# A decoder layer in 16 pipelined tiles: the order of output projection, x1's transposes and cross scores on TensorE

**Profile.** The page is one execution under the profiler, slowest core; times in us unless marked ns, Lnnn a source line. Parts: engine busy times, 40 slices in busy tenths (PEclk is TensorE's granted clock), DMA queues, the critical chain, the costliest instruction groups (busy, mean ns, idle before and its releaser), DMA issues.

```text
span 492.0 us, 11624 instructions
## 1 busy us (share of the span) xinstructions
PE 365.5 (74%) x3714; PEld 288.8 (59%) x3714; DVE 301.2 (61%) x1029; ACT 238.1 (48%) x589; POOL 192.4 (39%) x293
## 2 busy tenths in 40 slices
PE   2568778999899899899898888776621999996000
PEld 1456467777777677777776666554410888874000
DVE  3244444687687687787787766545450567775483
ACT  2023156557657557656665765672110444442254
POOL 6211111135334435334323422654220366666363
PEclk9878799999999999999999999775555899999555
DMA  7653543443547744434442221100013344441843
GB/s 198 192 155 87 128 89 98 120 114 89 130 111 247 219 114 104 125 98 109 108 109 46 66 52 48 33 23 22 22 45 101 110 145 147 137 142 59 252 146 114
DMA packets 97050, 54.81 MB, mean 111 GB/s; under 512 B 71006, under 2 KB 91871, under 8 KB 96736
## 3 DMA queue, kind: packets, MB, share of 16 engines
q1 hardware_dynamic: 93584, 45.61, 35.3%
q0 software_dynamic: 3408, 8.46, 4.9%
HBM read 31.82 MB, written 23.15 MB: 112 GB/s over the span
## 4 chain that ended last, share of the span: by engine, by line
issue 31%; PE 30%; POOL 18%; DMA 7%; ACT 5%; DVE 5%; SPq 2%; POOLq 0%; ACTq 0%
POOL d_rows L912 4%; PE SS L418 4%; DMA xT_in<-xT_dram 4%; PE X L707 3%; PE SS L419 2%; PE SS L420 2%; PE SS L683 2%; POOL x2s L897 2%; PE SS L549 2%; POOL qk_g L891 2%; POOL rstdx L918 1%; DVE m_pad L1012 1%; POOL x1b L907 1%; POOL rstd L904 1%; POOL xT_lo L884 1%
## 5 line engine op out<-in xcount | busy, mean ns | idle before, releaser
L732 ACT ACTIVATE arena<-SS 128x512 f32<-128x512 f32 x64 | 34.2, 590 | 31.1 <-PE SS L549 31.1
L979 POOL DMA_INDIRECT d_y<-y_sb,dest x39 | 38.1, 978 | 27.7 <-POOL dest L974 18.2
L1012 DVE TENSOR_REDUCE m_pad<-SS 128x4 f32<-128x512 f32 x64 | 39.7, 682 | 5.1 <-PE SS L450 4.7
L904 POOL TENSOR_TENSOR rstd<-ve,neg_half 128x1 f32<-128x1 f32 x16 | 8.8, 551 | 79.7 <-DVE nm L1070 79.7
L725 ACT ACTIVATE ex<-SS 128x512 f32<-128x512 f32 x64 | 34.6, 600 | 10.5 <-PE SS L603 10.5
L418 PE MATMUL X<-wqkv_hi,xT_hi 128*128 128x512 f32 (+1 forms) x64 | 24.7, 385 | 13.9 <-DVE wqkv_lo L1130 9.6
L1001 DVE TENSOR_SCALAR ex<-ex,ex_top 128x512 f32<-128x512 f32 x64 | 30.4, 535 | 1.6 <-ACT ex L725 1.6
L463 PE MATMUL X<-ex,v2w 128*32 128x128 f32 x512 | 20.8, 296 | 11.4 <-DVE ex L1001 11.4
L912 POOL DMA_INDIRECT d_rows<-x,pos_i x16 | 17.0, 1060 | 30.8 <-DVE pos_i L1098 30.7
L418 PE MATMUL SS<-wgu_hi,xbT_hi 128*128 x78 | 26.8, 344 | 1.2 <-issue 0.4
L713 ACT ACTIVATE xbT_hi<-SS 128x256 fp32r<-128x256 f32 x39 | 15.0, 384 | 26.3 <-PE SS L683 25.9
(11 more groups left out here) (225 smaller groups left out, 1130.9 us busy)
## 6 DMA issues: line engine op xcount, KB each, us to landing
d_qkv<-arena SPq DMA_DIRECT2D x16, 512.0 KB, 3.8
arena<-d_qkv SPq DMA_DIRECT2D x16, 512.0 KB
xb<-d_rows SPq DMA_DIRECT2D x39, 130.0 KB
arena<-d_y SPq DMA_DIRECT2D x16, 256.0 KB, 6.0
xT_in<-xT_dram SPq DMA_DIRECT2D x16, 128.0 KB, 3.3
x_in<-x_dram SPq DMA_DIRECT2D x16, 128.0 KB, 2.6
ctxT_in<-ctxT_dram SPq DMA_DIRECT2D x16, 128.0 KB, 2.0
d_attn<-attn_g SPq DMA_DIRECT2D x16, 128.0 KB, 1.8
```

What stands on the lines that cost most here:

```text
L732: nc.scalar.activation(p_s[:, b], SS[b][:], ACT.Exp, scale=SCALE).then_inc(p_exped, 1)
L979: nc.gpsimd.indirect_dma_start(d_y, bass.IndirectOffsetOnAxis(ap=dest[n % NDEST][:], axis=0), y_sb[n % NY][:], None, bounds_check=TRASH - ...
L1012: nc.vector.tensor_reduce(m_pad[:, b, T8:T8 + 4], SS[b][:].rearrange("p (i s) -> p i s", i=4), AX, ALU.max).then_inc(s_maxed, 1)
```

**Old kernel.**

| what | value |
|---|---|
| time, median of 3 runs | 492.37 us |
| the profiled execution's own time / its span | 493.75 us / 492.0 us |
| TensorE (PE) busy | 365.5 us, 74% |
| VectorE (DVE) busy | 301.2 us, 61% |
| ScalarE (ACT) busy | 238.1 us, 48% |
| GpSimd (POOL) busy | 192.4 us, 39% |
| PE busy in 17.9 us of full steps, 213.4 to 231.3 us | 16.66 us, clock 1.00 |
| PE busy in 20 us near the last steps, 340 to 360 us | 9.55 us, clock 0.50 |

**Computes.**

```python
x = _layernorm(x + attn(x, wq, wk, wv, wo))
# cross-attention
scores = jnp.clip(einsum('bhsd,bhtd->bhst', q, k) / scale, -50., 50.)
scores = jnp.clip(jnp.where(attend, scores, -10000.), -50., 50.)
probs = softmax(scores)
ctx = einsum('bhst,bhtd->bhsd', probs, v) -> (B, S, H)
delta = rs * (ctx @ Wo.T + bo)
delta = (delta - mu) / sqrt(var + eps) * ln_gamma + ln_beta
x = _layernorm(x + delta)
x = _layernorm(x + moe(x))      # top 2 of 8 experts
```

**Patch.** Four things. (1) On TensorE the cross scores (tC) move behind the cross output projection (tD) and x1's transposes (tB); on ScalarE the copy of x1's transposes moves ahead of the first cross exponential. (2) The row maxima of the self scores are transposed into bank X3 instead of X0, and the waits that X0 asked for are changed to fit: the transposes of the cross values no longer wait for the maxima to be read (`corrected`). (3) The bias of the cross output projection, held as a high and a low half, came by two matmuls with a rounded identity matrix; it now comes by one matmul of a matrix of ones with `bo_rows`, whose row 0 is the high half and whose row 1 the low half. (4) `bo_rows` is made once, by two more instructions of VectorE ahead of step 1, and the copy that made the rounded identity goes.

```diff
 # TensorE, step(j)
                 if tQ is not None:
                     pe.wait_ge(s_maxed, NB * tQ + NB)
-                    if tB is not None:
-                        pe.wait_ge(attnT_out, tB + 1)
+                    if tA is not None:
+                        pe.wait_ge(avT_out, tA + 1)
                     else:
-                        hold(pe, attn_g_out, count(j, 2))
-                        hold(pe, corrected, tQ)
-                    nc.tensor.transpose(X[0][:, 0:P], m_pad[:].rearrange("p b r -> p (b r)"), ident[:]
+                        pe.wait_ge(v_out, tN + 1)
+                    nc.tensor.transpose(X[3][:, 0:P], m_pad[:].rearrange("p b r -> p (b r)"), ident[:]
                                         ).then_inc(mT_done, 1)
...
                 if tD is not None:
                     pe.wait_ge(ctxn_done, tD + 1)
-                    if tQ is not None:
-                        pe.wait_ge(corrected, tQ + 1)
-                    elif tB is not None:
+                    if tB is not None:
                         pe.wait_ge(attnT_out, tB + 1)
...
-                if tC is not None:
-                    pe.wait_ge(kT_out, tC + 1)
-                    pe.wait_ge(qT_out, tC + 1)
-                    if tQ is not None:
-                        pe.wait_ge(p_exped, NB * tQ + NB)
-                    hold(pe, exp_done, SG * tC)
-                    (the 16 matmuls of the cross scores)
                 if tD is not None:
                     pe.wait_ge(ctxnT_out, tD + 1)
...
                     for c in range(KC):
                         nc.tensor.matmul(X[3][:, 0:D], ctxnT[:, c], wo2_sb[:, c], start=(c == 0), stop=False)
-                    nc.tensor.matmul(X[3][:, 0:D], ident_r[:], bo_hi[:], start=False, stop=False)
-                    nc.tensor.matmul(X[3][:, 0:D], ident_r[:], bo_lo[:], start=False, stop=True).then_inc(wo2_done, 1)
+                    nc.tensor.matmul(X[3][:, 0:D], ones_r[:], bo_rows[:], start=False, stop=True).then_inc(wo2_done, 1)
                 if tB is not None:
                     pe.wait_ge(x1_done, tB + 1)
...
                     for c in range(KC):
                         ins = nc.tensor.transpose(X[0][:, P * c:P * c + P], x1[:, P * c:P * c + P], ident[:])
                     ins.then_inc(x1T_done, 1)
+                if tC is not None:
+                    (the same waits and the 16 matmuls of the cross scores)
+                if tB is not None:
                     pe.wait_ge(x1T_out, tB + 1)
 # ScalarE, step(j)
-                if tC is not None:
-                    exp(0)
-                    exp(1)
                 if tB is not None:
                     act.wait_ge(x1T_done, tB + 1)
                     hold(act, q2_done, tB)
                     copy(flat(x1T[:]), X[0][:, 0:D]).then_inc(x1T_out, 1)
                 if tC is not None:
+                    exp(0)
+                    exp(1)
                     exp(2)
                     exp(3)
 # VectorE, step(j)
                     nc.vector.tensor_tensor(corr_r[:].rearrange("p (i s) -> p i s", i=4),
-                                            X[0][:, 0:P].unsqueeze(1).to_broadcast([P, 4, P]),
+                                            X[3][:, 0:P].unsqueeze(1).to_broadcast([P, 4, P]),
 # VectorE, once
+            nc.vector.tensor_scalar(bo_row[:], bo_hi[:].bitcast(F32), ident[:, 0:1], None, ALU.mult).then_inc(c_bo_lo, 1)
+            dve.wait_ge(c_bo_lo, 2)
+            nc.vector.scalar_tensor_tensor(bo_rows[:], bo_lo[:], ident[:, 1:2], bo_row[:], ALU.mult, ALU.add
+                                           ).then_inc(c_bo_lo, 1)
```

More of the change, by code:

```diff
@@ L88, in decoder_layer @@
         bo_hi = sb("bo_hi", [P, D], F32R)
-        bo_lo = sb("bo_lo", [P, D], F32R)
+        bo_lo = sb("bo_lo", [P, D])
+        bo_row = sb("bo_row", [P, D])
+        bo_rows = sb("bo_rows", [P, D], F32R)
         bet_sb = sb("bet_sb", [P, D])
@@ L98, in decoder_layer @@
         ident = sb("ident", [P, P])
-        ident_r = sb("ident_r", [P, P], F32R)
         ones = sb("ones", [P, P])
@@ L494, in step @@
                         pe.wait_ge(attn_g_out, count(j, 2))
-                        pe.wait_ge(corrected, count(j, 1))
                     for c in range(KC):
@@ L580, in step @@
                         pe.wait_ge(ctxnT_out, tD + 1)
+                    elif tB is not None:
+                        pe.wait_ge(attnT_out, tB + 1)
+                        hold(pe, x1T_out, tB)
                     else:
-                        pe.wait_ge(corrected, tQ + 1)
+                        hold(pe, attn_g_out, tA)
                     for s in range(SG):
@@ L594, in step @@
                                      ).then_inc(cum_done, 1)
+                if tD is not None:
+                    pe.wait_ge(ctxnT_out, tD + 1)
+                    if tP is not None:
+                        pe.wait_ge(qTs_out, tP + 1)
+                    elif tA is not None:
+                        pe.wait_ge(avT_out, tA + 1)
+                    hold(pe, lnx_step, 3 * tD)
+                    for c in range(KC):
+                        nc.tensor.matmul(X[3][:, 0:D], ctxnT[:, c], wo2_sb[:, c], start=(c == 0), stop=False)
+                    nc.tensor.matmul(X[3][:, 0:D], ones_r[:], bo_rows[:], start=False, stop=True).then_inc(wo2_done, 1)
+                if tB is not None:
+                    pe.wait_ge(x1_done, tB + 1)
+                    if tA is not None:
+                        pe.wait_ge(attn_g_out, tA + 1)
+                    else:
+                        pe.wait_ge(ctxnT_out, tD + 1)
+                    for c in range(KC):
+                        ins = nc.tensor.transpose(X[0][:, P * c:P * c + P], x1[:, P * c:P * c + P], ident[:])
+                    ins.then_inc(x1T_done, 1)
                 if tC is not None:
@@ L656, in _ @@
             pe.wait_ge(c_v1, 3)
-            pe.wait_ge(c_mats, 3)
-            pe.wait_ge(c_bo_hi, 1)
-            pe.wait_ge(c_bo_lo, 1)
+            pe.wait_ge(c_mats, 2)
+            pe.wait_ge(c_bo_lo, 3)
             step(5)
@@ L812, in _ @@
             copy(wqkv_hi[:], wqkv_in).then_inc(wqkv_hid, 1)
-            act.wait_ge(c_ident, 1)
-            copy(ident_r[:], ident[:]).then_inc(c_mats, 1)
             act.wait_ge(c_ones, 1)
@@ L1172, in _ @@
             nc.vector.tensor_tensor(bo_lo[:], bo_all[:], bo_hi[:].bitcast(F32), ALU.subtract).then_inc(c_bo_lo, 1)
+            dve.wait_ge(c_ident, 1)
+            nc.vector.tensor_scalar(bo_row[:], bo_hi[:].bitcast(F32), ident[:, 0:1], None, ALU.mult).then_inc(c_bo_lo, 1)
+            dve.wait_ge(c_bo_lo, 2)
+            nc.vector.scalar_tensor_tensor(bo_rows[:], bo_lo[:], ident[:, 1:2], bo_row[:], ALU.mult, ALU.add
+                                           ).then_inc(c_bo_lo, 1)
             step(1)
```

**Effect.** The edit saved 2.5% of the run time.

The kernel takes 480.84 us, the median of 4 runs (480.54 to 482.41), against 493.0 us for the kernel before in 4 runs (492.35 to 493.8): a ratio of 0.9747 with a 95% interval of 0.9721 to 0.9772. The profiled execution took 480.82 us, with a span of 479.0 us.

What follows compares the result with a forecast made beforehand. TensorE's in-order work and waits were taken to bound the pipelined steps, with clips and scatters limiting the gain; about 1.0 us in each of fourteen steps, 12.5 us in all, took 492.4 to 479.9 us, predicted as 480.0 us, range 475.5 to 486.5.

Steps and rivals of the forecast that it cites:

- Three waits and a matmul lie on TensorE's path: Full pipelined step: TensorE waits of 0.28, 0.50 and 0.47 us and a 0.29 us bias matmul go, together 1.54 us.
- Only part stays, since clips and scatters hold the step: Full step: scatters end at 243.13 us, clips at 247.12 us; TensorE, 1.5 us earlier, still waits for the last clip.
- 1.0 us of a step remains: Full step: of the 1.54 us taken off TensorE's path, an estimated 1.0 us stays as gain.
- Fourteen steps gain: Steps with stages tB, tC and tD together: fourteen gain, the first and last less, 12.5 us in all.
- Later exponentials hold up the clips: Cross exponentials: delay clips and cross values 0.3 us beyond the gain in 14 steps, about 496.5 us; slower: chance 0.06.

**Why the prediction held, and which of its terms did not.**

The main cause of the gain is TensorE's new order: the cross output projection and x1's transposes now fill the wait of 0.50 us before the cross scores, and the cross scores fill the wait of 0.47 us before the cross queries. With the order alone the kernel took 484.27 us where the kernel before took 493.98 us in the same comparison, and a full step fell from 17.94 to 17.14 us. The other bank for the row maxima, on top of it, takes the step to 16.70 us: with the bank alone put back it is 17.14 us again. The single bias matmul adds nothing to a step that can be measured: with two bias matmuls put back a full step is 16.71 us.

- **The forecast time.** 480.0 us was forecast with a range of 475.5 to 486.5 us; 480.84 us was measured. That it lies so near is partly luck. Between the profiled executions 13.0 us were gained, of which the thirteen steps behind the first router maximum gave 7.23 us (7.15 and 0.08 us); of the places that gave the other 5.77 us the forecast counted only one step ahead of that maximum.
- **Three waits and a matmul lie on TensorE's path, 1.54 us of a step.** The waits are all gone. But not every term was worth its length. With the bank and the single bias matmul but the old order a full step was only 0.11 us shorter, and the wait before the cross scores grew by 0.43 us, from 0.50 to 0.93 us. That wait ends with ScalarE's exponentials, which follow x1, and x1's statistics come from VectorE, so TensorE arrived earlier and waited longer: without the new order the bank was worth nothing. The bias matmul was counted with its busy time of 0.29 us, but it overlaps the next matmul, which starts 0.13 us after it; the 0.11 us that stayed are about that. This step of the prediction failed for the 0.28 us and the 0.29 us.
- **Only part stays, since clips and scatters hold the step.** This was right in kind. In the changed kernel TensorE does 24 of the 32 matmuls of the cross values and waits for the last clip (0.30 us), and VectorE's 0.57 us of idle time before the router maximum has closed up. With rstdx, the reciprocal root in the norm behind the cross output projection, computed by GpSimd ahead of its two scatters instead of behind them, the full step went from 16.70 to 16.20 us and the kernel to 473.99 us.
- **1.0 us of a step remains.** This was the mis-sized term: 1.24 us remains. The prediction counted the loop in waits and left out a delay inside it. Before, VectorE's product for the maxima ended at 234.39 us and the matmul that reads it started at 234.88 us; the transposes of the cross values stood between and waited for the same product. With the other bank they go first, and the reader starts 0.06 us after the product (the lines are below). The 0.43 us that this saves are the 0.44 us between 17.14 and 16.70 us.
- **Fourteen steps gain.** They did not. Eight steps gave 7.15 us, the next five 0.08 us, and the fourteenth lies ahead of the first router maximum. In ordinary full steps the gain is 1.24 us; the eight hold one where the experts' weights are loaded, which takes 19.02 us before and 20.12 us after. In the later steps TensorE had less to do and the second norm and the clips ended last in either order, so a shorter TensorE only waited longer, in the third of them 3.02 us before the cross values instead of 1.73 us.
- **What made up for it.** The step with cross scores but no more tile in the stage of x1 and the cross queries went from 15.40 to 13.41 us, 1.99 us less, at a granted clock of 0.50; with the order alone it took 12.91 us. There the cross output projection no longer stands behind the scores, so the second norm's statistics start 5.43 us after the router maximum instead of 7.77 us. Another 2.57 us were gained ahead of the first router maximum and 1.20 us behind the last.
- **Later exponentials hold up the clips.** The strongest way to a slower kernel, put at about 496.5 us (14 steps of 0.3 us on 492.4 us would be 496.6 us), did not come. The four exponentials end at 234.69 us and the clips start at 236.16 us, 1.47 us later, since the clips wait for the second norm. From the router maximum the exponentials start 0.30 us later than before (8.50 against 8.20 us), not 0.9 us.

The lines for the product and its reader, first before and then after the change:

```profile
233.71 0.68 DVE L1032 TENSOR_TENSOR corr_r<-X,unlike 128x512 fp32r<-128x512 f32 x1
...
234.88 0.51 PE L545 MATMUL SS<-corr_r,alike_r 12*128 12x512 f32 x4
```

```profile
225.21 0.68 DVE L1028 TENSOR_TENSOR corr_r<-X,unlike 128x512 fp32r<-128x512 f32 x1
...
225.95 0.51 PE L542 MATMUL SS<-corr_r,alike_r 12*128 12x512 f32 x4
```

The five later steps also show TensorE's clock. In the third of them, before the change, the granted clock was 1.00, the 2.4 GHz level, behind the wait of 1.73 us. After the change it was 0.66, a mean of the 2.4 and 1.2 GHz levels, behind the wait of 3.02 us, and 32 matmuls of the self-attention values took 1.94 us instead of 1.08 us. First the windows view of the kernel before and then of the changed one, behind their waits (columns: stretch, its length, then busy time of PE, PEld, DVE, ACT and POOL, the granted clock, DMA share and GB/s):

```profile
297.00:301.20 4.20, 3.65 (x74) 2.50 (x75) 1.59 (x5) 2.82 (x8) 1.48 (x2) 1.00 0.00 0
```

```profile
286.00:291.00 5.00, 4.86 (x73) 3.10 (x74) 1.18 (x3) 2.42 (x6) 1.16 (x2) 0.66 0.01 3
```

Then the timeline of the two, in the same order, the cross values with their wait and the self-attention values behind them:

```profile
297.55 1.52 PE L463 MATMUL X<-ex,v2w 128*32 128x128 f32 x32 [1.73 <-DVE ex L1001]
...
299.37 1.08 PE L484 MATMUL X<-arena 128*32 128x128 f32 x32
```

```profile
286.14 1.76 PE L464 MATMUL X<-ex,v2w 128*32 128x128 f32 x32 [3.02 <-DVE ex L997]
...
288.44 1.94 PE L485 MATMUL X<-arena 128*32 128x128 f32 x32
```

So that step, the third after the eight, is 0.57 us longer after the change than before: 17.30 us against 16.73 us. The Trainium skill says in "TensorE: Matmul & The Clock Gate", under "What's actually happening", that the gate is set by how busy the engine has recently been and that the two states are 1.2 and 2.4 GHz; the trace agrees in that both levels occur, 1.00 in full steps and 0.50 in the last steps, where TensorE has least to do. That the longer wait brought the clock down in the third step is not shown. With the old order put back, the same step had the wait of 1.73 us too, its granted clock was 0.65 behind it, and it took 17.75 us; behind the wait of 3.21 us in the next step of the changed kernel the 32 matmuls of the cross values took 1.52 us, as they did before.

What stays open are the 2.57 us ahead of the first router maximum and the 1.20 us behind the last one. With the old order put back the gain ahead of the first maximum was 4.64 us (101.28 us against 105.92 us), though that kernel as a whole is no faster than the one before by its interval; its profiled execution, of 488.08 us, was 5.15 us below the median of its own 11 runs. From 51 to 66 us that execution's granted clock was 1.00 where the kernel before and the changed one both have 0.77. So a part of this stretch differs from one profiled execution to the next with the clock, and no run here separates it from the change. The stretch behind the last maximum took 130.24 to 131.1 us in the six other kernels of the experiments, with and without each part of the change.

**What to carry to other kernels.**

On an engine that works in order, a wait is worth its length only if what it waited for isn't itself late: after taking one away, follow the step's loop through the other engines to the next wait, and look for delays between a result and its first reader, also where no wait is listed. Put independent work between a producer and its reader, and give a short transpose its own bank if sharing one puts other work in the way. A fix for the next limit can be useless or harmful before the first one is gone: rstdx ahead of the scatters took the changed kernel from 480.84 to 473.99 us, and the kernel before from 493.98 to 501.33 us.

**What the runs showed of the hardware that was not expected.**

The step with the load of the experts' weights (3 MB in two transfers, 7 and 12 us to landing) is longer after the change: it takes 3.42 us more than an ordinary one (20.12 against 16.70 us), where before it took 1.08 us more. In the timeline of the changed kernel GpSimd waits for the next tile of x and takes x1's root only afterwards, so TensorE stands before x1's transposes:

```profile
159.50 0.40 POOL L878 CAST xT_hi<-xT_in 128x256 fp32r<-128x256 f32 x1 [7.81 <-DMA xT_in<-xT_dram]
...
161.24 0.29 ACT L773 ACTIVATE nmr<-nm,rstd 128x1 f32<-128x1 f32 x1 [3.26 <-POOL rstd L900]
...
162.22 0.44 PE L612 MATMUL X<-ident,x 128*128 128x128 f32 x2 [1.37 <-ACT x L777]
```

The kernel before has the same wait on GpSimd, 6.99 us, but x1's transposes came later in its order, and ScalarE waited only 1.22 us. That the weights' load made the tile late is argued from its time in the same step; no run moved it. Nor is the late tile all of the 3.42 us. In the changed kernel with only the maxima's bank put back, GpSimd waited 7.80 us for the tile and TensorE 0.92 us before x1's transposes, yet the step took 18.52 us, 1.38 us more than an ordinary one of 17.14 us. There the granted clock stayed at 1.00; in the changed kernel it was 0.80 and then 0.78 in the two stretches of 4 us from 161.67 us on. What brought it down in the one and not in the other is open.
